# Cross-attention and quantised feed-forward on eight cores: the weights' total, their scales and one projection in other places, turned tiles at other addresses

### What does this kernel compute?

```python
def cross_attention(x, context, Wq, Wkv, Wo, g_in, g_out, null_kv):   # 16 heads of 64
    q = stable_layernorm(x, g_in) @ Wq * SCALE
    k, v = split(context @ Wkv)
    k, v = prepend(null_kv, k, v)                 # one null key and value for each head
    attn = softmax(q @ k.T)                       # fp32, 16 x 56 rows by 1501 keys
    return stable_layernorm((attn @ v) @ Wo, g_out)

def ffn(x, w_gate, w_up, w_down):                 # 128 -> 512 -> 128
    # _weight_quant(w): scale = 1 / clip(mean|w|); round(w * scale) clipped to -1..1, / scale
    # _act_quant(x):    scale = 127 / clip(max|x| of the row); rounded, clipped, / scale
    return bitlinear(silu(bitlinear(x, w_gate)) * bitlinear(x, w_up), w_down)

x = x + cross_attention(layernorm(x), context, ...)
x = x + ffn(layernorm(x), ...)
```

### Which lines change?

It moves the product that totals the weights from ahead of `project(0)` to behind the context sum of group 3; moves `weight_scales()` on VectorE from ahead of `drain_attn(2)` to behind `drain_attn(3)`; moves `project(3)` from ahead of the context sum of group 5 to behind `values_of(4)`. It also allocates the fp16 tiles and some small tensors first, which gives the turned tiles (`ctx_hi`, `ctx_lo`, `pT_hi`, `pT_lo`) and what they are turned from other addresses in SBUF, at multiples of 512 bytes; sizes stay as they were, and every tensor allocated behind them moves too.

```diff
+        part_max = sb("part_max", [P, TILES, BANKS])
...
+        wabs = sb("wabs", [P, 3])
+        ctx16_hi = sb("ctx16_hi", [P, WHOLE], F16)
+        ctx16_lo = sb("ctx16_lo", [P, WHOLE], F16)
+        ctx_hi = sb("ctx_hi", [P, CHUNKS, D], F16)
+        ctx_lo = sb("ctx_lo", [P, CHUNKS, D], F16)
+        p_hi = sb("p_hi", [P, PARTS, WHOLE], F16)
+        p_lo = sb("p_lo", [P, PARTS, WHOLE], F16)
+        pT_hi = sb("pT_hi", [P, CHUNKS, ROWS], F16)
+        pT_lo = sb("pT_lo", [P, CHUNKS, ROWS], F16)
+
         xin = sb("xin", [P, D])
...
@@ VectorE
             low_part(6)
             drain_attn(1)
             sum_weights(2)
-            weight_scales()
             drain_attn(2)
             for _ in range(SPARE_DVE):
                 dve.nop()
             drain_attn(3)
+            weight_scales()
             for _ in range(SPARE_DVE):
                 dve.nop()
             drain_attn(4)
@@ TensorE
             context_sum(2, 0, CHUNKS)
-            pe.wait_ge(weights_summed, 3)
-            nc.tensor.matmul(total, ones[:], wabs[:], start=True, stop=True).then_inc(weights_total, 1)
             project(0)
             values_of(1)
             context_sum(3, 0, CHUNKS)
+            pe.wait_ge(weights_summed, 3)
+            nc.tensor.matmul(total, ones[:], wabs[:], start=True, stop=True).then_inc(weights_total, 1)
             project(1)
             values_of(2)
             context_sum(4, 0, CHUNKS)
             project(2)
             values_of(3)
-            project(3)
             context_sum(5, 0, CHUNKS)
             values_of(4)
+            project(3)
             project(4)
```

More of the change, by code:

```diff
@@ L105, in build @@
         even, odd = scores[:, 0], scores[:, 1]
+        part_max = sb("part_max", [P, TILES, BANKS])
+        neg_max = sb("neg_max", [P, TILES])
+        exp_bias = sb("exp_bias", [P, TILES])
+        row_sum = sb("row_sum", [P, TILES])
+        inv_sum = sb("inv_sum", [P, TILES])
+        ctx_max = sb("ctx_max", [P, BANKS])
+        ctx_size = sb("ctx_size", [P, 1])
+        ctx_unit = sb("ctx_unit", [P, 1])
+        ctx_scale = sb("ctx_scale", [P, 1])
+        wabs = sb("wabs", [P, 3])
[7 more added lines that the diff above has]
+        pT_lo = sb("pT_lo", [P, CHUNKS, ROWS], F16)
         xin = sb("xin", [P, D])
@@ L130, in build @@
         ctxT_lo = sb("ctxT_lo", [P, KEYS], F32R)
[L131 to L138, removed]
         qk_hi = sb("qk_hi", [P, ROWS], F32R)
         qk_lo = sb("qk_lo", [P, ROWS], F32R)
[L141 to L144, removed]
         xw = sb("xw", [P, D])
@@ L153, in build @@
         probs = sb("probs", [P, PROBS, COLS])
[L154 to L158, removed]
         attnT = sb("attnT", [P, ROWS])
         values = sb("values", [P, PAIRS, N])
-        wabs = sb("wabs", [P, 3])
         wmean = sb("wmean", [P, 3])
```

### What does the profiler show before the change?

The page is one execution under the profiler, slowest core; times in us unless marked ns, Lnnn a source line. Parts: engine busy times, 40 slices in busy tenths (PEclk is TensorE's granted clock), DMA queues, the critical chain, the costliest instruction groups (busy, mean ns, idle before and its releaser), DMA issues.

```text
span 68.0 us, 1710 instructions; the slowest of 8 cores (65.4 to 68.0 us)
## 1 busy us (share of the span) xinstructions
PE 60.7 (89%) x489; PEld 47.1 (69%) x489; DVE 39.7 (58%) x107; ACT 33.4 (49%) x55; POOL 32.6 (48%) x44
## 2 busy tenths in 40 slices
PE   0998979999999999999999898999979599999950
PEld 0331666568986868988888667899949369959720
DVE  2043287298887968596997969221052228657840
ACT  0700029927999998989899960202020281213010
POOL 4836203970039899999899900288200003250000
PEclk9999975799999999999999999999999999999998
DMA  0398999999799599999993999996000000000000
GB/s 0 115 295 173 255 303 347 293 348 142 156 120 239 118 107 288 252 237 222 241 223 55 284 256 241 228 258 137 0 2 5 0 10 0 0 0 0 0 0 17
DMA packets 26792, 10.14 MB, mean 149 GB/s; under 512 B 25329, under 2 KB 25632, under 8 KB 26784
## 3 DMA queue, kind: packets, MB, share of 16 engines
q1 hardware_dynamic: 26640, 9.78, 69.6%
q10 hardware_dynamic: 144, 0.27, 1.1%
HBM read 3.72 MB, written 0.03 MB: 55 GB/s over the span
## 4 chain that ended last, share of the span: by engine, by line
PE 60%; DVE 14%; issue 8%; ACT 7%; DMA 4%; POOL 1%; DVEq 1%; ACTq 0%; POOLq 0%
PE attn L1008 7%; PE scores L898 7%; PE scores L912 5%; PE scores L900 5%; PE scores L899 5%; DMA xin<-in_x 4%; PE scores L1000 3%; PE side L981 3%; PE scores L1020 3%; PE attn L1036 3%; DVE neg_max L656 3%; DVE part_max L645 2%; ACT probs L507 2%; ACT p_hi L515 2%; PE scores L970 2%
## 5 line engine op out<-in xcount | busy, mean ns | idle before, releaser
L424 POOL TENSOR_TENSOR p_lo<-probs,p_hi 128x1501 f16<-128x1501 f32 x5 | 14.9, 2975 | 5.3 <-ACT p_hi L515 5.3
L507 ACT ACTIVATE probs<-scores,exp_bias 128x1501 f32<-128x1501 f32 x7 | 10.6, 1517 | 1.0 <-DVE exp_bias L663 0.9
L515 ACT CAST p_hi<-probs 128x1501 f16<-128x1501 f32 x7 | 10.1, 1447 | 0.5
L656 DVE TENSOR_REDUCE neg_max<-scores 128x1 f32<-128x1501 f32 x5 | 8.6, 1721 | 2.8 <-PE scores L900 2.8
L898 PE MATMUL scores<-ctxT_hi,qk_hi 128*128 128x512 f32 (+1 forms) x18 | 8.0, 446 | 0.0
L1008 PE MATMUL attn<-ones 128*128 128x128 f32 x64 | 7.9, 280 | 0.0
L1008 PEld LDWEIGHTS attn<-ones 128*128 128x128 f32 x64 | 7.4, 192 | 0.5 <-issue 0.5
L538 ACT COPY values<-scores 128x56 f32<-128x56 f32 (+1 forms) x6 | 1.3, 222 | 12.7 <-PE scores L970 12.7
L900 PE MATMUL side<-pT_hi,ctx_lo 128*128 128x128 f16 (+1 forms) x36 | 7.4, 237 | 0.0
L899 PE MATMUL side<-pT_lo,ctx_hi 128*128 128x128 f16 (+1 forms) x36 | 7.4, 237 | 0.0
L898 PE MATMUL side<-pT_hi,ctx_hi 128*128 128x128 f16 (+1 forms) x36 | 7.4, 237 | 0.0
(11 more groups left out here) (157 smaller groups left out, 129.5 us busy)
## 6 DMA issues: line engine op xcount, KB each, us to landing
ffn<-in_ffn SPq DMA_DIRECT2D x1, 768.0 KB, 10.2
wk<-in_wk SPq DMA_DIRECT2D x2, 256.0 KB, 5.7
ctxT<-in_ctxT SPq DMA_DIRECT2D x2, 256.0 KB, 5.4
wv<-in_wv SPq DMA_DIRECT2D x1, 512.0 KB, 10.2
wo<-in_wo SPq DMA_DIRECT2D x1, 512.0 KB, 11.5
wq<-in_wq ACTq DMA_DIRECT2D x1, 260.0 KB, 3.7
wq<-in_wq SPq DMA_DIRECT2D x1, 256.0 KB, 7.5
ctxT<-in_ctxT SPq DMA_DIRECT2D x1, 239.0 KB, 6.9
```

The costliest lines, as they stand in the source:

```text
L424: pool.tensor_tensor(p_lo[:, t % PARTS, 0:COLS], probs[:, t % PROBS, :], p_hi[:, t % PARTS, 0:COLS], ALU.subtract).then_inc(p_lo_ready[t], 1)
L507: nc.scalar.activation(probs[:, t % PROBS, :], tile_scores(t), ACT.Exp, bias=exp_bias[:, t:t + 1], accum_out=row_sum[:, t:t + 1]).then_inc ...
L515: nc.scalar.copy(p_hi[:, t % PARTS, 0:COLS], probs[:, t % PROBS, :]).then_inc(p_hi_ready[t], 1)
L656: dve.tensor_reduce(neg_max[:, t:t + 1], tile_scores(t), AX.X, ALU.max, negate=True).then_inc(maximum_found, 1)
```

### How fast was the old version?

| what | us |
|---|---|
| time, median of 3 runs (69.87 to 72.15) | 70.15 |
| the profiled execution's own time | 69.61 |
| its span on the slowest core (core 7) | 68.0 |
| spans of the other cores | 65.4 to 66.9 |
| TensorE busy (matmuls) | 60.7 (89% of the span) |
| VectorE busy | 39.7 (58%) |
| ScalarE busy | 33.4 (49%) |
| GpSimd busy | 32.6 (48%) |

### Faster or slower?

New time over old: 1.0147, so slower.

| what | before | after |
|---|---|---|
| median of 22 runs each, us | 70.23 (68.69 to 72.79) | 70.41 (69.63 to 72.63) |
| ratio, with 95% interval | | 1.0147 (1.0102 to 1.0191) |
| span of the profiled slowest core, us | 68.0 | 69.0 |
| spans of all cores, us | 65.4 to 68.0 | 66.8 to 69.0 |

The ratio says that the kernel became about 1.5% (1 us) slower, the medians differ by 0.3%, and the means of the two rows of 22 by -0.1% (70.63 and 70.55 us). The ratio leaves out, above all, runs more than 1.5% above the fastest of the same kernel, and in a later set of 25 runs of the kernel before those were 16, every one of them with a lowered clock on some core. So what the ratio shows is mainly that the short runs are gone: the fastest run took 68.69 us before and takes 69.63 now. That over all runs the kernel takes longer isn't shown.

A forecast was written before the change was run, and what follows sets the result against it. TensorE's own order was taken to bound the kernel. Savings of 0.47 and 0.84 us made 1.31, but the last drain, waiting for the clipping, kept only 0.1: forecast 70.0 us, range 69.0 to 70.7.

The forecast's parts named there:

- The early part: At the weights' total on TensorE: moved behind the third tile sum, its 0.47 us wait for VectorE goes; the 0.35 of work stays.
- From the start of the scales to the end of the rounding: From VectorE's scales to GpSimd's last rounding pass: 4.96 us, so starting later gives rounded weights at 52.16 instead of 48.10.
- The clipping and the small steps: On VectorE ahead of the last drain: 1.33 us, ending at 53.49, so that drain starts then against 53.60; 0.1 left.
- The fourth projection behind the values of tile 4: On TensorE: fills a hole spent waiting for ScalarE, saving 0.44 us wait and 0.40 work; last context sum starts 0.84 earlier.
- The alignment: Addresses of the turned tiles: may make the transposes quicker, but none is on the chain of waits, so given nothing.
- a chain of unchanged length: Everything behind the last drain: claimed to take as long as before, though TensorE waits over 1 us longer for that drain.
- the lost clock: Behind the longer idle time ahead of the last values: 18 warming products at half speed, up to 4 us late, about 74.
- The transposes have long been issued: Sync queue's transposes where the change acts: claimed issued long before their tiles are used, with TensorE's own order as the bound.

### Why was the prediction wrong?

The prediction was 70.0 us, all but no change (0.1 us gained), and 9% for slower by over 2%. Measured were 70.41 us over all runs and a ratio of 1.0147 (1.0102 to 1.0191) between the shorter runs of both kernels: there, 1 us was lost. That 70.41 lies near 70.0 is partly luck, as the sum behind 70.0 describes a run in which no clock falls, and none of the 22 was one.

**The main cause.** The scales of the weights, moved behind the drain of group 3, make VectorE's clipping, and with it the last drain, wait for GpSimd's rounding. What was saved ahead of that becomes idle time of TensorE, whose waits behind the context sum of group 3 add up to 1.9 to 2.0 us instead of 1.2. Behind them its granted clock fell to 0.50 on four of eight cores in the profiled run, and what it then did took 1.3 to 1.6 us longer (core 0: 1.33, core 3: 1.56, core 5: 1.46, against core 1 with the clock up). Over 22 runs 57% of the cores (101 of 176) had a mean clock below 0.98 ("low") against 18% (37 of 200) in 25 later runs of the kernel before, and in all 22 the slowest core was one of them. The kernel before had 7 of 25 runs without any such core, and these took 68.71 us in the mean; the changed kernel had no such run. This is what the ratio shows; a run of before with low cores was about as long as a run now (with two low cores 70.18 us in the mean, against 70.55 for the 22 runs of the changed kernel, which were taken at another time).

Over the eight kernels profiled (before, changed and the six variants), with 64 cores in all, the clock was lost behind 50 us on 9 of the 16 cores where TensorE waited 0.8 us or more for the last drain, on 3 of the 12 where it waited 1.2 us or more for the last transpose, and on 1 of the 36 others. With the hole filled by six unneeded products and all else as changed, the share of low cores fell to 17% and the ratio to 1.0035 (0.9967 to 1.0102), though the median of all its runs stayed long, 70.59 against 69.61 us: the products cost time of their own on cores with a late transpose. With the scales back at their old place the kernel was faster than before, 0.9853 (0.9797 to 0.9910), and 9% of the cores were low. The Trainium skill, page "TensorE: Matmul & The Clock Gate", section "What's actually happening", says that the slow clock is TensorE's default and that activity lifts it. The trace agrees as far as it goes: on core 0 the clock fell behind a wait of 1.7 us, stood at 0.50, the level of 1.2 GHz, from 52.4 to 55.7 us, where TensorE was busy for 3.29 of 3.30 us, and was at 1.00 behind that.

| kernel | TensorE's waits behind 44 us, without late transposes, us | low cores | lost behind 50 us, of 8 profiled | runs without a low core | ratio | median against before, us |
|---|---|---|---|---|---|---|
| before | 0.9 + 0.3 | 18% and 15% | 0 | 7 of 25, 4 of 19 | 1 | |
| new addresses alone | 0.9 + 0.3 | 16% | 1 | 1 of 10 | 1.0108 | 69.63, 69.61 |
| new order alone, old addresses | 0.2 + 0.3 to 1.6 | 45% | 4 | 0 of 10 | 1.0076 | 69.45, 69.61 |
| whole change | 0.2 + 1.7 | 57% | 4 | 0 of 22 | 1.0147 | 70.41, 70.23 |
| scales' and total's move alone, new addresses | 0.9 + 0.9 | 42% | 3 | 0 of 11 | 1.0069 | 69.64, 69.57 |
| whole change, hole filled | 0.2 + 0.2 | 17% | 1 | 3 of 11 | 1.0035 | 70.59, 69.61 |
| whole change, clipping behind the last drain | 0.2 + 0.3 | 6% | 0 | 2 of 4 | 0.9895 | 68.54, 69.61 |
| projection's move alone, new addresses | 0.2 + 0.3 | 9% | 0 | 5 of 10 | 0.9853 | 68.71, 69.57 |

(The first term is the wait for ScalarE's copies, the second that for the last drain, on cores whose transpose was in time; a late transpose takes from the second. With the order alone no transpose was quite in time, so a range stands there.)

Point by point:

- *The early part saves 0.47 us, by the wait at the weights' total.* Right in kind, a little small: 0.72 at the drain of group 3 on a core with its clock up (46.15 to 45.43). At the drain of group 2 it was 0.90 (43.15 to 42.25), so the product in its new place cost 0.18 and not its full 0.35.
- *From the start of the scales to the end of the rounding it takes 4.96 us.* Right: 4.95 (45.70 to 50.65).
- *The clipping and the small steps end behind the time at which the last drain could start, so 0.1 us is left of 1.31.* Right: 52.34 for 52.44. But even the cores that kept their clock had a mean span of 66.72 us, where those of the kernel before had 66.46, so no gain is seen there. With the clipping behind the drain the drains moved together by 1.46 us and the kernel took 0.9895 (0.9808 to 0.9982), so that wait was what held the gain.
- *The fourth projection behind the values of tile 4 lets the last context sum start 0.84 us earlier.* Right in kind: with this move alone the last two drains stood 2.53 us apart instead of 3.56, 1.03 us closer.
- *The alignment gives nothing.* No gain was seen: the new addresses alone had a median of 69.63 against 69.61 us and a ratio of 1.0108 (1.0021 to 1.0194). Whether they take something isn't settled.
- *"TensorE waits for it over 1 us longer than before, and all behind that drain is a chain of unchanged length."* **This is the step that failed.** The chain is of unchanged length only at an unchanged clock. The prediction did name the lost clock, but as a rare event of up to 4 us (9% for slower by over 2%), and its sum held nothing for it. It is frequent and smaller: 1.3 to 1.6 us where the fall came behind the last context sum, on 9 of 16 cores with a long wait for the drain. With eight cores and the slowest one counted, that is nearly every run.
- *The transposes have long been issued for the tiles then used.* Issued, yes, but not landed. The last one landed 4.9 to 6.0 us behind its issue on all eight cores, for 3.4 to 3.8 on seven of eight before, and the last context sum came earlier. On cores 6 and 7 TensorE waited 2.0 and 2.3 us for it. This is a second source of idle time and made core 7 the slowest. It isn't the main one: waits of up to 1.9 us were there with the clipping behind the drain, and that kernel was faster.

Open is why moving the order alone, with the old addresses, gave 1.0076 (1.0013 to 1.0139) and the whole change 1.0147: the intervals overlap, and the runs weren't taken side by side. The addresses may have a share of their own; no run decides it.

### What carries over to other kernels?

When a sum says that a gain ahead of a fixed point is lost in a wait, ask which engine does the waiting: if it is TensorE, compare its waits in that stretch before and after, each and in sum, since its clock may fall behind them. Look at the whole row of runs besides the ratio: a change can take away a kernel's short runs and leave its median nearly where it was. For a kernel whose time is the slowest of eight cores, weigh such an event by the chance that any one core has it, and read every core's clock, not only the slowest core's page. Of a group of moves, look for the one that only delays something: here the fourth projection's move alone was worth 1.5% by the ratio and 1.2% by the medians, and the late scales took all of it.

### What did the runs show of the hardware?

- The granted clock fell with quite short pieces of idle time: two waits of 0.5 us and one of 0.9, with work between them, came with 42% of low cores, and 0.9 (two waits) and 0.3 with 18%. With the same program some cores lost it and others did not: in one run of the changed kernel core 0 (wait 1.7 us) did and core 1 (wait 1.8 us) did not.
- Late transposes came with an early code load, though not with it alone. The kernel loads 16 KB of code on a queue of its own some 45 us into the span. Over the 64 cores profiled, where that load began up to 2.55 us behind the issue of the last transpose, its last packet was written 4.2 to 5.2 us behind the issue (32 of 32 cores); where it began 2.69 us or more behind, mostly 2.9 to 3.2 us (25 of 32). The landing itself was 4.7 to 5.8 us in the first group; in the second it was 3.4 to 3.8 on 17 cores and 5.0 or more on 15, eight of them with their last packet in time. This is read from the records alone; no run moved the load by itself, so whether the load holds up the transpose isn't shown.
